# Second attention of a four-layer kernel: the exponential moves to one ScalarE instruction a head, read straight from the bank of scores

## The chip, the cores and the metric

The kernel runs on one core of a Trainium2 chip (trn2). The metric is the device time of one execution in microseconds (us). The engines are named as in the profile: PE is TensorE's matmul side and PEld its weight loads, DVE is VectorE, ACT is ScalarE, POOL is GpSimd, SP is the engine that issues most of the DMAs. A "bank" is one of the eight banks of the matmul output memory, 128 partitions by 512 fp32 columns.

## The reference, cut to what matters

Four layers follow each other; each is a cross-attention with a gated residual and then a mixture-of-experts block. x is 8 tiles (batch entries) of 128 rows by 128, the context 8 tiles of 77 rows by 128, everything in fp32. Only the second layer's attention is touched by the change. It has 16 heads of width 64 and no mask:

```
scale = HEAD_DIM ** (-0.5)
kv = context @ w_kv
k, v = jnp.split(kv, 2, axis=-1)
q = _split_heads(x @ w_q)
...
dots = jnp.einsum('bhid,bhjd->bhij', q, k) * scale
attn = jax.nn.softmax(dots, axis=-1)
out = jnp.einsum('bhij,bhjd->bhid', attn, v)
...
out = jax.nn.relu(out @ w_out1) @ w_out2
mean = jnp.mean(out, axis=-1, keepdims=True)
var = jnp.var(out, axis=-1, keepdims=True)
return (out - mean) * jax.lax.rsqrt(var + 1e-05) * gamma
```

The first and the fourth attention have a mask and are computed by the same functions of the kernel along another branch (`m.masked`).

## The kernel before, in words

Each engine has one program, in order; they meet only through semaphores. An attention (class `Attention`, functions `mha_tensor`, `mha_vector`, `mha_scalar`) is a list of slots, and every engine walks the same list and does its own part of each slot. A *step* is one of the 8 batch tiles, b0 to b7; it has four *ticks*, one for each group g of 4 heads. In the code `n == 1` is the second attention.

The slots of a tick, in order, are: **S(g)**, scores of four heads, four matmuls of 154 columns into bank 0; then one projection F of the next tile (a q, k or v half); then **T(g-2)**, four transposes of the probabilities of the group two ticks back; then **X(g)**, the exponential of this tick's group; then at times another F; then **A(g-3)**, the product with v of the group three ticks back. Tick 0 has the projections q0 and k0, tick 1 q1, tick 2 k1, and tick 3 has Z (the first output projection of the tile before, eight blocks) ahead of v0, v1 behind X, and Y (the second output projection) at its end.

Which banks these use is fixed:

```
BANK = {"S": (0,), "T": (1,), "A": (2,), "R": (3,), "Z": (3,), "Y": (3,), "F": (4, 5, 6, 7)}
```

Each bank has two counters, `filled` (raised by the matmul that ends a use) and `taken` (raised by whoever has read the use for the last time). Before PE writes a bank it waits in `fill` until the use before has been taken; PE's program is in order, so everything behind that wait waits too.

Softmax of a group before: DVE reads bank 0 for the row maxima of the four heads (L892) and again to subtract them into the tile `sc` in SBUF (L896), and that subtraction raises `taken` of bank 0. ACT then takes the exponential of all four heads in one instruction, 128 x 308, from `sc` into `pr` (L969), with the scale 1/8 folded in. One tick later DVE adds up each head's row (`add_up`, L858), inverts the sums (L862) and multiplies (`divide`, L866), which releases T. ACT also moves out of their banks the projected q (L951) and v (L944), the transposed probabilities pT (L974) and the heads' output oT (L978), in the order of the slots: in a tick q or v first, then pT, then X, then oT.

The masked branch (first and fourth attention) does it otherwise: DVE adds the mask from bank 0 into `sc` and releases the bank by that, takes the negated maximum from `sc`, and ACT runs one exponential a head from `sc`, with the maximum as bias and the row sum from its accumulator (L964).

Behind the steps stand the norm of the output, the residual and the norm of the next block; DVE does them in places written out by hand (`between_order`): for this attention they begin in b6.

Of the kernel before, what the change touches and what calls it, by code (L numbers as in the profile page):

```python
# [8 lines left out]
ALU = mybir.AluOpType  # L9
ACT = mybir.ActivationFunctionType  # L10
AX_X = mybir.AxisListType.X

B = 8
S = 128
D = 128
K = 77
H = 16
G = 4
NG = H // G
# [113 lines left out]
def build(nc, A, out):  # L133
    ctx = ExitStack()
    with ctx:
# [5 lines left out]
        def sem(name):  # L141
            if name not in sems:
                sems[name] = ctx.enter_context(nc.semaphore(name))
            return sems[name]

        P = [ctx.enter_context(nc.psum_tensor(f"bank{i}", [128, 512], F32)) for i in range(8)]
# [52 lines left out]
        sc = sb("sc", [S, NG, G, K])  # L199
        pr = sb("pr", [S, NG, G, K])  # L200
# [156 lines left out]
        def after(eng, use):  # L357

            eng.wait_ge(taken[use[0]], use[1] + 1)
# [467 lines left out]
        def mha_vector(v, c, n):  # L827
            m = attn[n]

            def project(b, j, f):  # L830
                kind, part = m.fills[f]
                use = m.use("F", f, b)
                if n == 0 and kind != "v":
                    is_k = kind == "k"
                    pair, width = 2 * part + is_k, K if is_k else S
                    owner = (b, pair - 2) if pair >= 2 else (b - 1, pair + 2)
                    if owner[0] >= (-1 if is_k else 0):
                        v.wait_ge(sem("roped"), roped_to(*owner))
                    bank = read(v, use)[:, 0:4 * width].rearrange("p (n t) -> p n t", n=4)
                    across, along = rope[pair % 2][:, 1, :, 0:width], rope[pair % 2][:, 0, :, 0:width]  # L840
                    for to, table, done in ((across, sin, sem("crossed")), (along, cos, taken[use[0]])):
                        v.scalar_tensor_tensor(to, bank, 1.0 if is_k else m.scale, table[:, 0:width].unsqueeze(1).to_broadcast([128, 4, width]),  # L842
                                               ALU.mult, ALU.mult).then_inc(done, 1)
                    v.wait_ge(sem("crossed"), turned_to(b, pair))
                    v.stream_shuffle(across, across, PARTNERS).then_inc(sem("turned"), 1)  # L845
                if n == 1 and kind == "k":

                    bank = read(v, use)
                    pair, heads = key_slot(b, part)
                    for e, done in ((0, sem("k_low")), (1, taken[use[0]])):  # L850
                        p_ = slice(64 * e, 64 * e + 64)
                        v.tensor_copy(pairs[pair % 2][p_, :, heads + e:heads + 4:2, :],
                                      bank[p_, 0:4 * K].rearrange("p (n b t) -> p b n t", n=2, b=2)).then_inc(done, 1)


            def add_up(g, b):
                v.wait_ge(sem(f"probs{n}"), NG * b + (g + 1))
                v.tensor_reduce(total[:, g, :], pr[:, g, :, :], AX_X, ALU.add).then_inc(sem(f"sum{n}"), 1)  # L858

            def invert(g, b):  # L860
                v.wait_ge(sem(f"sum{n}" if n == 1 else f"probs{n}"), NG * b + (g + 1))
                v.reciprocal(rc[:, g, :], total[:, g, :]).then_inc(sem(f"inverse{n}"), 1)  # L862

            def divide(g, b):
                v.wait_ge(sem(f"inverse{n}"), NG * b + (g + 1))
                v.tensor_tensor(pr[:, g, :, :], pr[:, g, :, :], rc[:, g, :].unsqueeze(2).to_broadcast([S, G, K]), ALU.mult)\  # L866
                 .then_inc(sem(f"weights{n}"), 1)

            def work(kind, g, b, j):
                if kind == "S":  # L870


                    use = m.use("S", g, b)
                    before = (g - 1, b) if g else (NG - 1, b - 1)
                    weights = (b, g) != (0, 0)
                    raw = read(v, use)[:, 0:G * K].rearrange("p (h k) -> p h k", h=G)
                    group = sc[:, g, :, :]
                    if m.masked:
                        bias = (bias0 if n == 0 else bias3)[:, bass.ds(b, 1), :].to_broadcast([S, G, K])
                        v.tensor_tensor(group, raw, bias, ALU.add).then_inc(taken[use[0]], 1)  # L880
                        raw = group
                    if m.masked:
                        if weights:
                            invert(*before)
                        after(v, use)
                        v.tensor_reduce(mx[:, g, :], raw, AX_X, ALU.max, negate=True).then_inc(sem(f"max{n}"), 1)  # L886
                        if weights:
                            divide(*before)
                        return
                    if weights:  # L890
                        add_up(*before)
                    v.tensor_reduce(mx[:, g, :], raw, AX_X, ALU.max).then_inc(sem(f"max{n}"), 1)  # L892
                    if weights:
                        invert(*before)
                    v.wait_ge(sem(f"max{n}"), NG * b + (g + 1))
                    v.tensor_tensor(group, raw, mx[:, g, :].unsqueeze(2).to_broadcast([S, G, K]), ALU.subtract)\  # L896
                     .then_inc(taken[use[0]], 1)
                    if weights:
                        divide(*before)
                elif kind == "N":  # L900
                    if (g, b) == (NG - 1, B - 1):
                        if n == 1:
                            add_up(g, b)
                        invert(g, b)
                        divide(g, b)
                elif kind != "X":
                    use = m.use(kind, g, b)
                    if kind == "Y":
                        bank = read(v, use)
                        if n == 1:  # L910
                            v.tensor_copy(one(yb, b), bank[:, 0:D]).then_inc(taken[use[0]], 1)
                        else:
                            v.scalar_tensor_tensor(one(arrived if n == 3 else x, b), bank[:, 0:D], tg[:, n:n + 1], one(x, b),
                                                   ALU.mult, ALU.add).then_inc(taken[use[0]], 1)

            def extra(s, tick):
                for place, stage, t in between_order(n):
                    if place == (s, tick) and stage == 0:
                        after(v, m.use("Y", 0, t))
                between_vector(v, c, n, (s, tick))  # L920
                if n == 3 and (s, tick) == (B, 2):
                    choose(v, c, 0)

            def begun():
                if n == 0:
                    loaded(v, "mask")
                    c(v.tensor_scalar(bias0[:, :, :], maskI[:, :, :], 0, NEG, ALU.is_equal, ALU.mult))
                    v.wait_ge(sem("tg"), 1)
                    v.wait_ge(sem("constants"), CONSTANTS)
                    for b in range(B):  # L930
                        after(v, uses["cx", b])

            rounds(v, m, project, work, begun, extra)

        def mha_scalar(a, n):
            m = attn[n]

            def project(b, j, f):
# [10 lines left out]
                if n == 1 and kind == "q":  # L949
                    bank = read(a, use)  # L950
                    nc.scalar.activation(qT[j][:, 4 * part:4 * part + 4, :], bank[:, :].rearrange("p (n t) -> p n t", n=4),  # L951
                                         ACT.Copy).then_inc(taken[use[0]], 1)
                if kind == "qk":
                    bank = read(a, use)
                    nc.scalar.activation(qT[j][:, 0, :], bank[:, 0:S], ACT.Identity, scale=m.scale).then_inc(sem("q_taken"), 1)
# [2 lines left out]
                    nc.scalar.activation(k3[:, :], bank[:, S:S + K], ACT.Copy).then_inc(taken[use[0]], 1)  # L958

            def work(kind, g, b, j):  # L960
                if kind == "X" and m.masked:
                    a.wait_ge(sem(f"max{n}"), NG * b + (g + 1))
                    for i in range(G):
                        last = nc.scalar.activation(pr[:, g, i, :], sc[:, g, i, :], ACT.Exp, bias=mx[:, g, i:i + 1],  # L964
                                                    accum_out=total[:, g, i:i + 1])
                    last.then_inc(sem(f"probs{n}"), 1)
                elif kind == "X":
                        after(a, m.use("S", g, b))
                        nc.scalar.activation(pr[:, g, :, :], sc[:, g, :, :], ACT.Exp, scale=m.scale).then_inc(sem(f"probs{n}"), 1)  # L969
                elif kind != "N":  # L970
                    use = m.use(kind, g, b)
                    if kind == "T":
# [846 lines left out]
```

## Time and profile before

| | |
|---|---|
| time of three runs | 707.72 us median, 703.06 to 712.85 |
| the profiled execution | 711.86 us, its span 710.1 us, so 1.8 us lie outside the span |
| busy share of the span | PE 85%, PEld 71%, DVE 56%, ACT 46%, POOL 24% |
| mean granted clock of TensorE | 0.897 of full speed |
| the second attention's steps | first scores at 203.18 us, last output projection at 324.71 us |

Busy shares are averages over stages with different limits; which engine a stage waits for is read from that stage alone. The granted clock is given as a share: 1.00 is TensorE's level of 2.4 GHz, 0.50 the one of 1.2 GHz, and a number between says that the stretch held both. A row of a timeline gives the start in us, the duration in us, the engine, the line of the kernel, the operation, what it writes <- reads with the shape, and in brackets how long the engine had been idle before it and what ended that.

### The profile page before, as it was taken

To read this page: it belongs to the slowest core of one execution; us is meant where nothing else is said; L and a number is where in the kernel's file an instruction comes from. 1 tells how busy PE (TensorE), PEld (TensorE's weight loads), DVE (VectorE), ACT (ScalarE), POOL (GpSimd) and SP (SyncE) were. 2 spreads that over 40 slices of the span, in tenths; PEclk is the share of its full clock that TensorE was granted. 3 is DMA by queue.
4 is the path that set the end of the run, shared out by engine and by line. 5 is a ranking of instruction groups with operands and counts; after the bars stand their busy time and mean duration, and the time that the engine had idled before them with its cause. 6 is when DMAs were issued, how large, how long until landed. Compare 5 with 4: busy or idle time off the path is not lost.

```text
span 710.1 us, 12871 instructions
## 1 busy us (share of the span) xinstructions
PE 604.5 (85%) x4255; PEld 502.9 (71%) x4255; DVE 398.9 (56%) x1301; ACT 327.7 (46%) x1042; POOL 171.6 (24%) x211
## 2 busy tenths in 40 slices
PE   4689999889789999987999887999998688875386
PEld 4457776769677877765998676899988455544386
DVE  4797888636656776685335646211134566686132
ACT  1267667720035554433433112533443699960264
POOL 6644353200120000112220303121200322234134
PEclk9899999989979999977999557999999799985599
DMA  7300000031099400000117000010100000000462
GB/s 221 80 1 2 2 1 1 1 119 37 9 219 210 73 1 1 1 1 0 32 45 216 15 1 0 31 31 30 59 16 0 1 1 1 1 1 30 124 191 82
DMA packets 33404, 33.55 MB, mean 47 GB/s; under 512 B 8128, under 2 KB 26940, under 8 KB 33349
## 3 DMA queue, kind: packets, MB, share of 16 engines
q1 hardware_dynamic: 31013, 29.17, 16.6%
q10 hardware_dynamic: 1472, 2.10, 1.0%
q0 software_dynamic: 864, 1.59, 0.6%
q8 instruction: 30, 0.49, 0.3%
q14 instruction: 25, 0.20, 0.1%
HBM read 22.54 MB, written 10.76 MB: 47 GB/s over the span
## 4 chain that ended last, share of the span: by engine, by line
PE 60%; DVE 19%; ACT 9%; POOL 4%; issue 4%; DMA 3%; SPq 1%; POOLq 0%; ACTq 0%; DVEq 0%
PE bank L1233 15%; PE bank L730 6%; ACT pr L964 4%; PE bank L767 4%; PE bank L705 4%; PE bank L1213 3%; PE bank L1214 3%; PE bank L1215 3%; PE bank L775 3%; PE bank L782 3%; DVE rope L842 3%; DVE xn L537 2%; DVE rope L845 2%; PE bank L713 2%; DVE stats L515 2%
## 5 line engine op out<-in xcount | busy, mean ns | idle before, releaser
L1391 DVE SCALAR_TENSOR_TENSOR x<-bank,r_cb,x 128x128 f32<-128x128 f32 x192 | 54.2, 344 | 115.2 <-PE bank L1233 114.8
L530 POOL TENSOR_TENSOR rstd<-ve,exponent 128x1 f32<-128x1 f32 (+1 forms) x56 | 34.6, 618 | 295.1 <-DVE ve L520 295.1
L964 ACT ACTIVATE pr<-sc,mx 128x77 f32<-128x77 f32 x256 | 88.4, 348 | 24.7 <-DVE mx L886 24.7
L974 ACT ACTIVATE pT<-bank 77x512 f32<-77x512 f32 x96 | 56.3, 587 | 36.2 <-PE bank L775 35.9
L775 PE MATMUL bank<-ident,pr 128*77 128x128 f32 x384 | 62.0, 287 | 5.7 <-DVE pr L866 5.5
L1300 ACT ACTIVATE hT<-bank,spare 128x512 f32<-128x512 f32 x64 | 43.1, 689 | 49.8 <-PE bank L1215 49.6
L775 PEld LDWEIGHTS bank<-ident,pr 128*77 128x77 f32 x384 | 48.3, 156 | 21.2 <-issue 17.4
L1233 PEld LDWEIGHTS bank<-we,hT 128*128 128x128 f32 x512 | 60.1, 193 | 1.9 <-DMA we<-in_L_experts 0.6
L1233 PE MATMUL bank<-we,hT 128*128 128x128 f32 x512 | 60.4, 276 | 0.4 <-DMA we<-in_L_experts 0.4
L1233 PEld LDWEIGHTS bank<-spare,hT 128*128 128x128 f32 x512 | 59.5, 192 | 1.2
L1233 PE MATMUL bank<-spare,hT 128*128 128x128 f32 x512 | 59.5, 275 | 0.0
L866 DVE TENSOR_TENSOR pr<-pr,rc 128x308 f32<-128x308 f32 x96 | 52.4, 545 | 0.1
L632 ACT ACTIVATE xnT<-bank 128x512 f32<-128x512 f32 x16 | 9.5, 596 | 90.7 <-PE bank L624 90.7
L964 ACT ACTIVATION_READ_ACCUMULATOR pr<-sc,mx 128x1 f32 x256 | 48.2, 188 | 0.0
L782 PE MATMUL bank<-pT,va 77*64 77x128 f32 x512 | 43.0, 290 | 3.4 <-ACT oT L978 3.4
L782 PEld LDWEIGHTS bank<-pT,va 77*64 77x64 f32 x512 | 27.2, 138 | 23.4 <-issue 12.8
L1213 PE MATMUL bank<-tokens_high,w_high 128*128 128x512 f32 x96 | 41.9, 436 | 0.0
L880 DVE TENSOR_TENSOR sc<-bank,bias 128x308 f32<-128x308 f32 x64 | 30.1, 470 | 17.8 <-PE bank L770 12.0
L1214 PE MATMUL bank<-tokens_low,w_high 128*128 128x512 f32 x96 | 39.2, 408 | 0.0
L1215 PE MATMUL bank<-tokens_high,w_low 128*128 128x512 f32 x96 | 38.9, 405 | 0.0
L713 PE MATMUL bank<-xnT,wide_weights 128*128 128x128 f32 x256 | 36.8, 291 | 0.0
L767 PE MATMUL bank<-pairs,qT 128*128 128x154 f32 x128 | 26.4, 332 | 11.4 <-POOL pairs L1020 4.5
(261 smaller groups left out, 1235.3 us busy)
## 6 DMA issues: line engine op xcount, KB each, us to landing
sent<-far SPq DMA_DIRECT2D x1, 8514.0 KB, 45.4
spare<-in_L_experts SPq DMA_DIRECT2D x16, 256.0 KB, 2.7
hT<-in_L_experts SPq DMA_DIRECT2D x15, 256.0 KB, 3.4
we<-in_L_experts SPq DMA_DIRECT2D x24, 128.0 KB, 2.1
wide_weights<-in_L_experts SPq DMA_DIRECT2D x1, 2048.0 KB, 10.6
pairs<-sent SPq DMA_DIRECT2D x8, 129.0 KB, 3.3
wide_weights<-in_L_xattn_w_kv ACTq DMA_DIRECT2D x2, 512.0 KB, 6.1
qT<-sent SPq DMA_DIRECT2D x6, 129.0 KB, 2.6
```

The lines of the kernel that those rows point to most:

```text
L713: last = nc.tensor.matmul(bank[:, i * S:(i + 1) * S], w[f"L{n}{kind}"][:, o:o + 128], xnT[:, b, :], start=True, stop=True)
L767: last = nc.tensor.matmul(bank[:, 2 * i * K:2 * (i + 1) * K], qT[j][:, h // 2, :], pairs[b // 2 % 2][:, b % 2, h:h + 2, :], start=True, st ...
L775: last = nc.tensor.transpose(bank[0:K, i * S:(i + 1) * S], pr[:, g, i, :], ident[:, :])
L782: last = nc.tensor.matmul(bank[p_, i // 2 * S:(i // 2 + 1) * S], va[j][:, h * 64:(h + 1) * 64], pT[g][:, i, :], start=True, stop=True)
L866: v.tensor_tensor(pr[:, g, :, :], pr[:, g, :, :], rc[:, g, :].unsqueeze(2).to_broadcast([S, G, K]), ALU.mult)\
L964: last = nc.scalar.activation(pr[:, g, i, :], sc[:, g, i, :], ACT.Exp, bias=mx[:, g, i:i + 1], accum_out=total[:, g, i:i + 1])
L974: nc.scalar.activation(pT[g][:, :, :], bank[0:K, :].rearrange("p (h t) -> p h t", h=G), ACT.Copy)\
L1213: nc.tensor.matmul(bank[:, :], w1_high[j][:, block], tokens_high[:, half, :], start=True, stop=False)
L1214: nc.tensor.matmul(bank[:, :], w1_high[j][:, block], tokens_low[:, half, :], start=False, stop=False)
L1215: last = nc.tensor.matmul(bank[:, :], w1_low[j][:, block], tokens_high[:, half, :], start=False, stop=True)
L1233: last = nc.tensor.matmul(bank[:, t * D:(t + 1) * D], h[:, nb, t * S:(t + 1) * S], we[n][j][:, offset + nb * D:offset + (nb + 1) * D], sta ...
L1391: last = v.scalar_tensor_tensor(x[:, tile, :], bank[:, t * D:(t + 1) * D], s3["cb"][:, tile, bass.ds(2 * i + j, 1)], x[:, tile, :], ALU.mu ...
```

## The change

For the second attention alone:

- q is multiplied by the scale 1/8 when ACT moves it out of its bank (Identity with a scale in the place of Copy); the number of instructions is the same.
- DVE's subtraction and its sum of the rows are gone. DVE now takes the negated maximum from bank 0, nothing else of the scores.
- ACT's exponential becomes four instructions of 128 x 77, each reading bank 0 itself, with the negated maximum as bias; each puts its row sum into `total` from the accumulator.
- `taken` of bank 0 is now raised by the fourth exponential, no longer by DVE's subtraction. DVE's inversion of the group before waits for the same count.

```
-            def add_up(g, b):
-                v.wait_ge(sem(f"probs{n}"), NG * b + (g + 1))
-                v.tensor_reduce(total[:, g, :], pr[:, g, :, :], AX_X, ALU.add).then_inc(sem(f"sum{n}"), 1)
...
             def invert(g, b):
-                v.wait_ge(sem(f"sum{n}" if n == 1 else f"probs{n}"), NG * b + (g + 1))
+                if m.masked:
+                    v.wait_ge(sem(f"probs{n}"), NG * b + (g + 1))
+                else:
+                    after(v, m.use("S", g, b))
                 v.reciprocal(rc[:, g, :], total[:, g, :]).then_inc(sem(f"inverse{n}"), 1)
...
                     if weights:
                         invert(*before)
-                    v.wait_ge(sem(f"max{n}"), NG * b + (g + 1))
-                    v.tensor_tensor(group, raw, mx[:, g, :].unsqueeze(2).to_broadcast([S, G, K]), ALU.subtract)\
-                     .then_inc(taken[use[0]], 1)
+                    if m.masked:
+                        after(v, use)
+                    v.tensor_reduce(mx[:, g, :], raw, AX_X, ALU.max, negate=True).then_inc(sem(f"max{n}"), 1)
                     if weights:
                         divide(*before)
...
                     nc.scalar.activation(qT[j][:, 4 * part:4 * part + 4, :], bank[:, :].rearrange("p (n t) -> p n t", n=4),
-                                         ACT.Copy).then_inc(taken[use[0]], 1)
+                                         ACT.Identity, scale=m.scale).then_inc(taken[use[0]], 1)
...
-                if kind == "X" and m.masked:
+                if kind == "X":
+                    use = m.use("S", g, b)
+                    scores = sc[:, g, :, :] if m.masked else P[use[0]][:, 0:G * K].rearrange("p (h k) -> p h k", h=G)
                     a.wait_ge(sem(f"max{n}"), NG * b + (g + 1))
                     for i in range(G):
-                        last = nc.scalar.activation(pr[:, g, i, :], sc[:, g, i, :], ACT.Exp, bias=mx[:, g, i:i + 1],
+                        last = nc.scalar.activation(pr[:, g, i, :], scores[:, i, :], ACT.Exp, bias=mx[:, g, i:i + 1],
                                                     accum_out=total[:, g, i:i + 1])
-                    last.then_inc(sem(f"probs{n}"), 1)
-                elif kind == "X":
-                        after(a, m.use("S", g, b))
-                        nc.scalar.activation(pr[:, g, :, :], sc[:, g, :, :], ACT.Exp, scale=m.scale).then_inc(sem(f"probs{n}"), 1)
+                    last.then_inc(sem(f"probs{n}") if m.masked else taken[use[0]], 1)
```

## Rows read from the trace of the kernel before

**Rows 1.** Windows, b1 to b5: length; busy of PE, PEld, DVE, ACT, POOL; clock.

```profile
215.44:284.86 69.42, 69.01 (x552) 55.35 (x551) 46.35 (x124) 36.69 (x87) 0.00 (x0) 1.00 0.36 66
```

**Rows 2.** Chain that ended last, step b3: start, length, what (L767 S, L730 Z).

```profile
243.44 0.53 PE bank L767 x4
...
246.41 0.72 PE bank L767 x4
...
249.04 0.72 PE bank L767 x4
...
251.31 0.72 PE bank L767 x4
...
252.12 2.02 PE bank L730 x16
...
257.30 0.53 PE bank L767 x4
```

**Rows 3.** Timeline of step b3: X(0) to X(3), and what released S(3).

```profile
245.86 0.45 ACT L969 ACTIVATE pr<-sc 128x308 f32<-128x308 f32 x1
...
249.03 0.45 ACT L969 ACTIVATE pr<-sc 128x308 f32<-128x308 f32 x1
...
250.70 0.48 DVE L896 TENSOR_TENSOR sc<-bank,mx 128x308 f32<-128x308 f32 x1
...
251.24 0.79 PE L767 MATMUL bank<-spare,qT 128*128 128x154 f32 x4
251.26 0.45 ACT L969 ACTIVATE pr<-sc 128x308 f32<-128x308 f32 x1
...
256.01 0.45 ACT L969 ACTIVATE pr<-sc 128x308 f32<-128x308 f32 x1
```

**Rows 4.** Timeline of ACT in the first attention: first and last instruction of one group.

```profile
108.41 0.36 ACT L964 ACTIVATE pr<-sc,mx 128x77 f32<-128x77 f32 x1 [1.23 <-DVE mx L886]
...
109.71 0.18 ACT L964 ACTIVATION_READ_ACCUMULATOR pr<-sc,mx 128x1 f32 x1
```

**Rows 5.** Single lines: duration in ns (min/median/max), first and last start, forms.

```profile
L951 ACT ACTIVATE qT<-bank x16: 579/597/598, 194.4 to 289.1; 128x512 f32<-128x512 f32 x16
...
L955 ACT ACTIVATE qT<-bank x8: 260/278/278, 549.0 to 613.5; 128x128 f32<-128x128 f32 x8
...
L958 ACT ACTIVATE k<-bank x8: 222/230/231, 549.2 to 613.7; 128x77 f32<-128x77 f32 x8
...
L858 DVE TENSOR_REDUCE total<-pr x32: 464/474/477, 207.3 to 317.6; 128x4 f32<-128x308 f32 x32
...
L896 DVE TENSOR_TENSOR sc<-bank,mx x32: 478/479/480, 204.4 to 315.0; 128x308 f32<-128x308 f32 x32
```

**Rows 6.** Timeline: X(0) of b0, and S(0) of b1, b6 and b7.

```profile
206.71 0.46 ACT L969 ACTIVATE pr<-sc 128x308 f32<-128x308 f32 x1
...
215.44 0.79 PE L767 MATMUL bank<-pairs,qT 128*128 128x154 f32 x4
...
284.86 0.69 PE L767 MATMUL bank<-spare,qT 128*128 128x154 f32 x4
...
300.84 0.69 PE L767 MATMUL bank<-spare,qT 128*128 128x154 f32 x4
```

**Rows 7.** Waits within 203 to 325 us: in total us, times, longest.

```profile
PE bank L767 <- DVE sc L896: 6.5, 4, 2.4
```

**Rows 8.** Windows of PE: length, busy, granted clock; and Z of b5 in the second.

```profile
290.00:294.00 4.00, 2.52 (x22) 1.00 0.00 0
294.00:298.00 4.00, 3.94 (x18) 0.57 0.03 6
...
604.00:608.00 4.00, 2.82 (x28) 1.00 0.00 0
608.00:612.00 4.00, 4.00 (x29) 0.57 0.02 6
...
294.19 3.65 PE L730 MATMUL bank<-oT,wide_weights 128*128 128x128 f32 x16
```

More of the change, by code:

```diff
@@ L881, in work @@
                         raw = group
[L882 to L892, printed above, removed]
                     if weights:
                         invert(*before)
-                    v.wait_ge(sem(f"max{n}"), NG * b + (g + 1))
-                    v.tensor_tensor(group, raw, mx[:, g, :].unsqueeze(2).to_broadcast([S, G, K]), ALU.subtract)\
-                     .then_inc(taken[use[0]], 1)
+                    if m.masked:
+                        after(v, use)
+                    v.tensor_reduce(mx[:, g, :], raw, AX_X, ALU.max, negate=True).then_inc(sem(f"max{n}"), 1)
                     if weights:
@@ L901, in work @@
                     if (g, b) == (NG - 1, B - 1):
-                        if n == 1:
-                            add_up(g, b)
                         invert(g, b)
```

## The prediction, made before the change was run

> **What bounds the kernel now.** I read the windows of the stage that is touched first, then the chain that ended last within one step, then the timeline of the same step, and only then the sizes of single lines. The windows [rows 1] are to show one thing: through steps b1 to b5 PE is busy 69.01 of 69.42 us at the full clock, while DVE is busy 46.35 and ACT 36.69. A step is 69.42 / 5 = 13.88 us of PE work without a hole. DVE's load, which the change makes lighter, costs nothing here. The chain agrees: in step b3 [rows 2] S(0) runs to 243.97, S(1) to 247.13, S(2) to 249.76, S(3) to 252.03 and the next S(0) to 257.83, all of it PE's own line of work. The timeline [rows 3] gives the second thing needed, where ACT stands: X(0) starts at 245.86, X(1) at 249.03, X(2) at 251.26, X(3) at 256.01. From the end of S(g) to the start of X(g) that is 1.89, 1.90, 1.50 and 3.98 us. X is not waiting for DVE in these steps. It stands in ACT's order behind the projections and the transposes of its tick, which PE computes after S(g). Now set X against the next scores: X(1) starts at 249.03 and PE comes to S(2) at 249.04; X(2) at 251.26 and S(3) had been started at 251.24. Today that is harmless, since DVE's subtraction has emptied bank 0 long before.
>
> **The change part by part.** *What it removes.* On DVE 32 sums of 0.474 us and 32 subtractions of 0.479 us [rows 5], 0.95 us a group and 30.5 us in all. In b1 to b5 they lie beside PE's work and bring nothing; in b6 and b7, where the norms load DVE, PE did wait for the subtraction, 6.5 us in 4 waits [rows 7].
>
> *q with a scale.* The same 16 instructions of 0.597 us. Identity with a scale is seen at 128 columns, 0.278 us, beside a Copy of 77 at 0.230 [rows 5]: 0.05 us for 51 columns more, so no surcharge for the scale. Nothing.
>
> *The longer X.* One instruction of 0.45 us [rows 3] becomes four with accumulator reads. The same form, from SBUF, takes 1.48 us a group in the first attention: 108.41 to 109.71 + 0.18 [rows 4]. From a bank it is not seen here. The nearest price below is a plain move of 77 columns out of a bank, 0.230 us [rows 5], so 4 x 0.23 = 0.92 us for a group; above, the 1.48. I take 1.48, as that row has the exponential, the bias and the accumulator. The Trainium skill (Perfetto Trace Analysis, Optimizing Scalar/DVE Operations) gives ScalarE some 93 ns of access overhead on SBUF and 51 on PSUM; by that, an estimate, a group would be 0.17 us cheaper and the sum below some 5 us smaller. No row here has the two forms side by side.
>
> *The bank held longer.* This is the part that decides. There is one bank for S, and PE's S(g+1) now waits until the fourth exponential of X(g) has read it. Behind that wait stands PE's whole program: projections, transposes, A, Z. ACT reaches X(g) as late as today, since what stands ahead of it there hangs on PE work behind S(g); the maximum (one DVE pass of 0.47 in the place of two) is ready earlier. So one tick, from the end of S(g) to the end of S(g+1), becomes: today's distance from S(g) to X(g), plus 1.48 for X, plus 0.06 from the release to PE's start (250.70 + 0.48 to 251.24 [rows 3]), plus 0.79 for S from a standing start [rows 3]; 2.33 us behind each X. The four ticks are 1.89 + 2.33 = 4.22, then 4.23, 3.83 and 6.31: 18.59 us in the place of 13.88, +4.71 a step. What used to hide X was A and a key projection behind it; what is left of them covers part of the loop and is counted, as the loop contains only what stands ahead of X.
>
> *The sum at the full clock.* b1 to b5: 5 x 4.71 = 23.6. b0: X(0) ends at 206.71 + 1.48 [rows 6], S(1) starts at 208.25, and three loops follow of 2.33 each with 1.4 (no T yet), 1.5 and 1.95 (3.98 less the Z of 2.02 [rows 2], which b0 lacks) ahead of X: S(0) of b1 at 220.1 and not 215.44, +4.6. b6 has no key projections: 18.59 less 0.53 = 18.06 against 300.84 - 284.86 = 15.98 [rows 6], +2.1. In b7 DVE's norms end the waits, X is longer by 1.03 and DVE shorter by 0.95, so some 0.1 a group, +0.3 (between -1 and +2). Together **+30.6 us**.
>
> *The clock.* PE's holes a step become 18.59 - 13.88 = 4.7 us, 1 to 1.6 us in each of three ticks in a row, so from the end of S(0) to that of S(3) PE works 8.06 us (252.03 - 243.97 [rows 2]) of 12.3. Twice the trace shows what follows a stretch with such holes: PE busy 2.52 of 4.00 us, and the next window has the clock at 0.57; busy 2.82 of 4.00 in the fourth attention, and the next has 0.57 [rows 8]. 0.57 is nearly all at 1.2 GHz. Z then took 3.65 us [rows 8] and not 2.02 [rows 2]. If this comes once a step, at S(3) and Z, it costs 1.63 + 0.7 (S(3) again at half speed) = 2.3 us, as both stand in the loop of tick 3; for b1 to b6, 6 x 2.3 = **13.8 us**. If it begins one tick earlier, S(2), k1 and a T more run at half speed, some 1.7 us more a step. The fourth attention repeats its holes each step and the clock fell once in the rows that I saw, so a fall in each step is not certain. The Trainium skill (TensorE: Matmul & The Clock Gate, A second HAM failure mode: psum-queue depth-cycling) says that PE pausing briefly and often between groups while it cycles through banks can make the clock swing between its two levels; by that rule the time is the 752 below and not 738. Rows 8 bear it out so far, in b6 alone for this stage.
>
> **The sum.** The profiled execution took 711.86 us, 4.1 above the median of the runs. The terms added to it give 711.86 + 30.6 + 13.8 = 756.3; the edit has no reason to cost another amount in another execution, so on the median 707.72 it is 752.1. I predict **752 us**. A measurement of this kernel tells about 2%, 14 us, from no change.
>
> **The rivals.** *B, the clock holds.* The loop as above, the clock stays up as in most steps of the fourth attention: 707.7 + 30.6 = 738 us. For it: the holes are no longer than 1.6 us. Against it: they come three in a row, with 8.06 of 12.3 us worked.
>
> *C, X from the bank is cheap.* At 0.92 us a group each loop is 0.56 shorter, and tick 3 falls back to PE's own 5.80 (257.83 - 252.03): 3.66 + 3.67 + 3.27 + 5.80 = 16.40, +2.5 a step. 12.6 for b1 to b5, 2.4 in b0, nothing in b6, -2 in b7: +13, 721 us, and 735 with the clock's term. Against it: the accumulator read and the bias belong to each of the four.
>
> *D, not slower: the work fits.* The mechanism is throughput. ACT gets 20 x (1.37 - 0.35) = 20 us more in b1 to b5 (starts in a row, without the overlap), 57 of 69.4, so it is not the bound, PE stays full, and DVE's relief takes back up to the 6.5 us of rows 7: 701 to 708, point 704 us. It decides from the point at which X(g) has ended before PE comes to S(g+1). In the rows X(1) would have to end 0.01 us after it starts, so it needs an X that ACT takes ahead of the tick's transposes, and the order of the slots is not changed.
>
> *E, the clock stays low through the stage.* Of a loop of 18.59 us, 4 x 1.54 are X and its release and some 4 x 0.5 the move of pT ahead of it; the other 10.4 are PE's and double: 7 x 10.4 + 30.6 more, about 811 us. Against it: Z and v give PE 4 us of dense work each step, and the clock was back after the Z of rows 8.
>
> **How the numbers follow.** A, the forecast, 0.52; B 0.30; C 0.10; D 0.05; E 0.03. The range takes in A and B: its low end is B with an X 0.2 us on the way to its lower bound, 738 less 4 x 7 x 0.2 = 732; its high end is A with a low clock that begins a tick earlier, 752 + 6 x 1.7 = 762, and the 4 us by which the profiled execution lies above the median, 766. C's lower part, D and E are left out, under 0.2. Slower by over 2% means above 722: A, B, E and most of C, 0.91. Within 2%: most of D and the rest of C, 0.07. Faster by over 2%, below 693.6: 0.02, as DVE's relief would have to give 14 us and rows 7 hold 6.5.
>
> **What will show it.** PE's waits at S (L767) should be put down to the exponential, some 1.1, 1.6, 1.6 and 0.3 us in the ticks of b1 to b5, and steps 18.6 us long or, with the clock, near 21. A group of X should span 1.48 us from first start to last accumulator read. DVE's busy time falls by 30 us. Windows over S(3) and Z show the clock near 0.55 if A is right, 1.00 if B. I am wrong if PE's S does not wait (D), if X spans about 0.9 (C), or if steps are not longer by the same amount from b1 to b5.

## The result and the profile after

The changed kernel takes 738.38 us (median of 4 runs, 735.12 to 742.79), the kernel before 706.98 beside it: a ratio of 1.0414, interval 1.0361 to 1.0468, 31.4 us slower. It lies in the predicted range (732 to 766), but not where the likeliest case put it (752): it is where case B, the same loop with the clock holding, put it (738). The profiled execution took 738.98 us with a span of 737.2.

The page's busy line of the changed kernel (busy us, share, instructions):

```profile
PE 607.2 (82%) x4255; PEld 503.8 (68%) x4255; DVE 372.4 (51%) x1237; ACT 353.8 (48%) x1266; POOL 171.8 (23%) x211
```

DVE lost 26.5 us of work (398.9 before) and ACT gained 26.1 (327.7), while the span grew by 27.1. That the last two numbers are nearly the same is a trap: the profiled execution of the kernel before came to this attention 3.7 us later (first S(0) at 203.18 us, in the changed kernel at 199.52), and the attention itself grew by 31.9 us (below).

The window of b1 to b5 of the changed kernel, from S(0) of b1 to S(0) of b6, with the columns of [rows 1]:

```profile
218.20:306.19 87.99, 70.05 (x552) 55.42 (x551) 29.99 (x85) 52.33 (x226) 0.00 (x0) 1.00 0.18 37
```

A step is 87.99 / 5 = 17.60 us and not 13.88. PE does the same work (70.05 against 69.01 in [rows 1]), now with 18 us of holes, at the full clock.

The chain that ended last in step b3 of the changed kernel (start, length, what), where [rows 2] show PE alone:

```profile
253.40 0.79 PE bank L767 x4
254.19 0.91 PE bank L713 x8
...
255.12 0.60 ACT qT L937
255.72 0.48 ACT pT L959
256.20 1.23 ACT pr L952 x8
257.43 0.04 issue
257.47 0.79 PE bank L767 x4
...
261.53 0.79 PE bank L767 x4
262.33 0.52 PE bank L719 x4
262.85 0.45 PE bank L775 x4
...
263.32 0.59 ACT pT L959
263.92 1.22 ACT pr L952 x8
...
265.18 0.79 PE bank L767 x4
265.98 1.78 PE bank L730 x16
...
269.73 1.23 ACT pr L952 x8
...
271.00 0.79 PE bank L767 x4
```

This is the loop. Between S(0) at 253.40 and S(1) at 257.47 lie a projection of PE, ACT's move of it, the move of pT, and only then the exponential that frees bank 0. PE's waits at the scores in the window of b1 to b5 (total us, times, longest), and from the timeline of b1 S(2), X(2), S(3) and the start of X(3), with what the two S waited for:

```profile
PE bank L767 <- ACT pr L952: 17.5, 15, 1.4
```

```profile
226.32 0.79 PE L767 MATMUL bank<-pairs,qT 128*128 128x154 f32 x4 [1.35 <-ACT pr L952]
...
228.61 0.31 ACT L952 ACTIVATE pr<-bank,mx 128x77 f32<-128x77 f32 x1
...
229.72 0.20 ACT L952 ACTIVATION_READ_ACCUMULATOR pr<-bank,mx 128x1 f32 x1
...
229.97 0.79 PE L767 MATMUL bank<-pairs,qT 128*128 128x154 f32 x4 [1.31 <-ACT pr L952]
...
234.42 0.32 ACT L952 ACTIVATE pr<-bank,mx 128x77 f32<-128x77 f32 x1
```

15 waits in 5 steps: three a step, as the fourth, ahead of S(0), is too short to be listed. From the end of S(2) (226.32 + 0.79) to X(2) are 1.50 us, the distance of [rows 3] to the hundredth. The group itself takes 228.61 to 229.92, 1.31 us.

### The profile page after: what moved, and what is told of

It is laid out like the page before. It is cut to its first block, busy times and chain, and to the rows that moved or that the text cites. A ratio compares the mean times of both kernels' runs of the same rounds, so it can differ in the third digit from the quotient of the medians.

```text
span 737.2 us, 13031 instructions
## 1 busy us (share of the span) xinstructions
PE 607.2 (82%) x4255; PEld 503.8 (68%) x4255; DVE 372.4 (51%) x1237; ACT 353.8 (48%) x1266; POOL 171.8 (23%) x211
## 3 DMA queue, kind: packets, MB, share of 16 engines
q0 software_dynamic: 864, 1.59, 0.6%
## 4 chain that ended last, share of the span: by engine, by line
PE 55%; ACT 17%; DVE 17%; POOL 4%; issue 4%; DMA 3%; SPq 0%; POOLq 0%; ACTq 0%; DVEq 0%
PE bank L1218 14%; ACT pr L952 9%; PE bank L730 6%; PE bank L767 5%; ACT pT L959 3%; PE bank L1198 3%; PE bank L1199 3%; PE bank L705 3%; PE bank L1200 3%; DVE rope L842 3%; PE bank L713 2%; DVE xn L537 2%; PE bank L775 2%; DVE rope L845 2%; DVE stats L515 2%
## 5 line engine op out<-in xcount | busy, mean ns | idle before, releaser
L861 DVE RECIPROCAL rc<-total 128x4 f32<-128x4 f32 x96 | 16.6, 173 | 63.9 <-PE bank L767 54.2
L767 PE MATMUL bank<-pairs,qT 128*128 128x154 f32 x128 | 25.9, 327 | 27.2 <-ACT pr L952 17.1
L767 PEld LDWEIGHTS bank<-pairs,qT 128*128 128x128 f32 x128 | 18.8, 197 | 33.2 <-ACT pr L952 20.6
L767 PE MATMUL bank<-spare,qT 128*128 128x154 f32 x128 | 27.3, 340 | 17.0 <-ACT pr L952 15.2
L952 ACT ACTIVATE pr<-bank,mx 128x77 f32<-128x77 f32 x128 | 39.3, 322 | 1.1 <-DVE mx L885 1.1
```

The costliest lines, as they stand in the source:

```text
L767: last = nc.tensor.matmul(bank[:, 2 * i * K:2 * (i + 1) * K], qT[j][:, h // 2, :], pairs[b // 2 % 2][:, b % 2, h:h + 2, :], start=True, st ...
L952: last = nc.scalar.activation(pr[:, g, i, :], scores[:, i, :], ACT.Exp, bias=mx[:, g, i:i + 1], accum_out=total[:, g, i:i + 1])
```

## The experiments

Theory H: PE's next scores wait for the exponential that holds the only bank, and the exponential stands in ACT's order behind PE work that follows the scores. Rival L: ACT's 26 us more are the time lost. Steps below are a fifth of the time from S(0) of b1 to S(0) of b6 in the profile; ratios are to the kernel before, run on the same chip.

| kernel | S(0) of b1, b6 | step us | median us | ratio | interval |
|---|---|---|---|---|---|
| before | 215.44, 284.86 | 13.88 | | 1 | |
| changed | 218.20, 306.19 | 17.60 | 738.38 | 1.0414 | 1.0361 to 1.0468 |
| copy_out | 212.00, 286.50 | 14.90 | 712.05 | 1.0035 | 0.9999 to 1.0072 |
| two_banks | 214.31, 288.06 | 14.75 | 713.48 | 1.0052 | 1.0027 to 1.0076 |
| early_x | 212.82, 286.15 | 14.67 | 710.60 | 1.0018 | 0.9990 to 1.0045 |
| short_x | 216.32, 289.18 | 14.57 | 712.84 | 1.0051 | 1.0028 to 1.0074 |
| copy_late | 212.26, 280.52 | 13.65 | 704.96 | 0.9947 | 0.9923 to 0.9972 |
| early_s3 | 209.77, 281.59 | 14.36 | 708.00 | 0.9997 | 0.9966 to 1.0028 |
| early_s3_dve | 209.11, 279.26 | 14.03 | 709.91 | 1.0023 | 0.9998 to 1.0049 |
| double_x | 227.89, 360.61 | 26.54 | 807.34 | 1.138 | 1.1325 to 1.1436 |
| before_late | 211.38, 279.74 | 13.67 | 705.67 | 0.9973 | 0.9940 to 1.0006 |
| late_s3 | 209.51, 277.78 | 13.65 | 700.89 | 0.9913 | 0.9876 to 0.9950 |

**copy_out: the bank freed by a copy.**

```
+                    else:
+                        v.tensor_copy(group, raw).then_inc(taken[use[0]], 1)
+                        raw = group
...
-                    scores = sc[:, g, :, :] if m.masked else P[use[0]][:, 0:G * K].rearrange("p (h k) -> p h k", h=G)
+                    scores = sc[:, g, :, :]
```

> The changed kernel, but DVE copies the scores from bank 0 into SBUF and frees the bank by that; the maximum and the four exponentials read the copy. ScalarE's four instructions stay, the bank is no longer held by them. Theory H (the held bank: PE's next scores wait for the fourth exponential): the hold is gone, steps b1 to b5 go back to 13.9 us, whole kernel within 1% of the kernel before, 700 to 714 us. Rival L (ScalarE's load: its busy time grew by 353.8 - 327.7 = 26.1 us and the span by 27.1): the exponentials from SBUF are even longer (1.48 us a group and not 1.31), so 738 to 744 us.

712.05 us. ACT still does four exponentials a group (357.8 us busy in all, 353.8 in the changed kernel), and 3.8 of the 4.1% are gone: L falls as the main cause. But the step is 14.90, 1.0 more than H allowed. The timeline of this run, step b4, ACT's last move of oT and Z:

```profile
266.09 0.36 ACT L962 ACTIVATE oT<-bank 128x256 f32<-128x256 f32 x1
...
266.60 2.02 PE L730 MATMUL bank<-oT,wide_weights 128*128 128x128 f32 x16 [0.94 <-ACT oT L962]
```

So the longer exponentials do have a second place on the path: oT stands behind them in ACT's order, and Z needs it.

**two_banks: two banks for the scores.**

```
+        if hidden:
+            self.BANK = dict(self.BANK, S=(0, 4), F=(5, 6, 7))
+            self.PROJECTED = self.BANK["F"]
```

> The changed kernel, but the second attention's scores alternate between banks 0 and 4, and its projections have three banks in the place of four. Theory H: the fourth exponential has a whole tick more before PE needs its bank, PE's waits at the scores go, steps near 13.9 us, 700 to 712 us, a little below the kernel before where DVE's norms used to be late (b6, b7). If three banks for the projections bind, up to 0.5 us a step more. Rival L: 738 us, as ScalarE does the same work.

713.48 us, steps 14.75. The waits at the scores are gone in b1 to b5, so H holds; the same wait of Z for oT is left, 0.9 us in the step from 244 to 258 us. The whole is just above the range that H gave: that wait was not in it, and with three banks the projections ahead of b0 once waited 5.4 us for the key copies.

**early_x: the exponential ahead of the tick's other moves.**

```
-            due("X", g, g, 0, 3)
+            due("X", g, g, 0, 1 if hidden else 3)
```

> The changed kernel, but the exponentials stand directly behind the scores in the slot list of the second attention, ahead of the tick's projection and transposes, so ScalarE takes them first. One bank for the scores as in the changed kernel. Theory H: from the end of the scores to the first exponential 0.6 us (maximum 0.47 and its release) and not 1.5 to 4.0; a tick of the loop is 0.6 + 1.31 + 0.05 + 0.79 = 2.75 us, so ticks of 3.16, 2.75, 2.75 and 5.80, a step of 14.5 us, 704 to 714 us. Rival L: 738 us.

710.60 us, steps 14.67: one bank, the same instructions, another order, and 2.9 of the 3.72 us that the change adds to a step are gone. Of the 0.8 us that are left, 0.7 stand where the loop was put, at S(2) and S(3), here of b3:

```profile
248.21 0.79 PE L767 MATMUL bank<-spare,qT 128*128 128x154 f32 x4 [0.23 <-ACT pr L952]
...
251.01 0.79 PE L767 MATMUL bank<-spare,qT 128*128 128x154 f32 x4 [0.45 <-ACT pr L952]
```

**short_x: the exponential as short as before, still from the bank.**

```
+                    if not m.masked:
+                        read(a, use)
+                        nc.scalar.activation(pr[:, g, :, :], scores, ACT.Exp).then_inc(taken[use[0]], 1)
+                        return
```

> The changed kernel with the row maximum left out of the softmax (no maximum is computed or subtracted): one exponential of 128x308 straight from the bank, some 0.43 us, frees it; DVE adds the rows up as in the kernel before. ScalarE's load is that of the kernel before, the bank is still held until the exponential, which stands behind the tick's projection and transposes. Theory H: each loop is shorter by 1.31 - 0.43 = 0.88 us: ticks of 3.16, 3.17, 2.77 and 5.80 (PE's own), a step of 14.9 us, 1.0 above the kernel before, 711 to 717 us. Rival L: 707 us or less, as ScalarE's load is as before and DVE's is lighter.

712.84 us, steps 14.57 (14.9 expected). ACT's load is that of the kernel before (326.4 us busy, 327.7 there), DVE's lighter (378.2 and 398.9), and the kernel is still slower, by 0.28 to 0.74%: the hold costs even without a longer exponential.

**double_x: the bank held twice as long.**

```
+                    for i in range(0 if m.masked else G):
+                        nc.scalar.activation(sc[:, g, i, :], scores[:, i, :], ACT.Exp, bias=mx[:, g, i:i + 1],
+                                             accum_out=unused[:, g, i:i + 1])
```

> The changed kernel with each exponential done twice, the first time into tiles that nobody reads; bank 0 is held about 1.2 us longer in each group. Theory H alone: each of the four ticks is 1.2 us longer, the step 17.60 + 4.8 = 22.4 us, the whole 738 + 7.5 x 4.8 = 774 us, the granted clock in b1 to b5 at 1.00. With the clock's term of the prediction: PE's holes are 2.2 to 2.8 us in three ticks in a row, the clock falls once a step and adds 2 us or more a step, 786 us or more, and the clock in b1 to b5 below 1.00.

807.34 us (two executions), steps 26.54 where the loop at the full clock gives 17.60 + 4 x 1.22 = 22.48. The other 4.1 us a step go with the clock: PE is busy 94.53 us for the work that took it 70.05 in the changed kernel, 4.9 us more a step, part of it beside the loop; one wait of 1.3 us for DVE, 0.3 a step, is in the 4.1 too. Windows of PE (length, busy, clock), b1 to b5 and then one stretch of b4, and its chain:

```profile
227.89:360.61 132.72, 94.53 (x551) 0.76 0.04 9
...
316.00:320.00 4.00, 2.15 (x12) 0.87 0.00 0
320.00:324.00 4.00, 1.94 (x12) 0.50 0.00 0
324.00:328.00 4.00, 4.00 (x20) 0.50 0.00 0
```

```profile
320.71 1.21 ACT sc L953 x8
321.93 1.22 ACT pr L956 x8
...
323.19 1.39 PE bank L768 x4
324.59 3.41 PE bank L731 x16
```

S(3) at 1.39 and Z at 3.41 us: this is the clock's term of the prediction, in its place, in a kernel whose bank is held 1.2 us longer in each tick.

**copy_late: oT ahead of the exponential.** copy_out with `due("X", g, g, 0, 5 if hidden else 3)`.

> The run that copies the scores out (copy_out) with the exponentials put at the end of the tick, behind the move of the heads' output oT. In copy_out a step took 14.88 us and not 13.87, as Z (the output projection, in tick 3) waited 0.94 us for the last oT, which ScalarE moved only after two groups of the longer exponentials. Theory Z (that wait is all of the 1.0 us): oT comes first, Z does not wait, steps 13.9 to 14.1 us, 1.0 x 7 less than copy_out, 703 to 707 us. Rival (ScalarE's order no longer matters, its load does): steps stay at 14.9, 712 us.

704.96 us, steps 13.65, below what was expected (13.9 to 14.1) and below the kernel before's 13.88. Z no longer waits for oT in b1 to b5: that wait was the whole of copy_out's 1.0 us, and the order gave 0.2 more.

**early_s3 and early_s3_dve.** early_x with `self.BANK = dict(self.BANK, S=(0, 3), Z=(1,), Y=(1,))`; the second also has the last oT moved by DVE.

> The run with the exponentials directly behind the scores (early_x), and the scores alternate between banks 0 and 3, while Z and Y use bank 1 beside the transposes; the projections keep their four banks. In early_x PE still waited some 0.3 and 0.5 us a step for the bank (steps of 14.65). Theory H: with the second bank those waits go; what is left late is oT ahead of Z, some 0.4 us, so steps of 14.0 to 14.4 us and 705 to 709 us. Rival L (any longer use of ScalarE costs): no better than early_x.

708.00 us, steps 14.36, as expected: S no longer waits in b1 to b5, Z waits 2.7 us for oT in 6 waits, 0.45 a step.

> early_s3, and DVE, which the change relieved by 30 us, moves the oT of the last group of a tile (one of four) in ScalarE's place. Theory H and Z together: neither the bank nor oT is late, steps of 13.9 us as in the kernel before, and b6 shorter than its 15.98 us there (14.2 in early_x): 702 to 706 us, 0.3 to 0.9% under the kernel before. Rival: DVE's key copies put oT later than ScalarE did, 708 us or more.

Steps fell to 14.03, yet the whole took 709.91 us, a miss. b6 took 14.65 us against 14.01 in early_s3, but the attention still ended no later (last Y at 318.50 and 318.83 us). The profiled span is 3.4 us longer, and that comes behind the attention, where the code is the same; why was not settled.

**before_late and late_s3: the order alone, and the change with both repairs.** before_late is the kernel before with the exponential at the end of the tick; late_s3 is early_s3 with it there.

> The kernel before, unchanged but for the place of the exponential at the end of the tick (control for copy_late, which is 0.5% under the kernel before with steps of 13.63 us). If that gain is the order of the slots alone, this takes 704 to 706 us and its steps are 13.6 us. If it comes from the row sums that DVE no longer makes, this stays at 707 to 710 us, or is slower, as its sums and its inversion wait for the later exponential.

705.67 us, steps 13.67: the order alone gives the shorter steps (also the 0.2 us of copy_late), and 0.27% that the interval does not part from nothing. So copy_late's gain cannot be put down to the softmax.

> The changed softmax (straight from the bank, no copy) with the two things that the runs so far found: the scores alternate between banks 0 and 3 (Z and Y in bank 1), so the bank's hold has a tick to spare, and the exponentials stand at the end of the tick, behind the move of oT, so that Z is not late. Theories H and Z: steps of 13.6 to 13.8 us as in copy_late (13.63), DVE lighter by another 0.48 us a group, which only b6 and b7 can use: 702 to 706 us, equal to copy_late (704.96) or up to 2 us under it. Rival: with the exponential in the next tick the bank is held into the scores after next, or the transposes wait for Z or Y in the shared bank: 708 us or more.

700.89 us, 0.87% under the kernel before (0.50 to 1.24%), below the 702 to 706 that were expected, and the best version found. Against before_late, which has the order alone (705.67), it is 4.8 us lower; the two intervals overlap a little, so the size of what is not the order's is known only roughly. Its window of five steps' length:

```profile
209.00:278.00 69.00, 69.00 (x560) 55.88 (x561) 30.09 (x86) 56.40 (x228) 0.00 (x0) 1.00 0.36 76
```

PE has no hole, with ACT busy 56.40 us, more than the 52.33 in the changed kernel's 87.99. b6 takes 12.80 us against 15.98 before and 14.15 in before_late. S(3) of b6 in before_late, copy_late and late_s3, in this order:

```profile
288.32 0.79 PE L767 MATMUL bank<-spare,qT 128*128 128x154 f32 x4 [1.59 <-DVE sc L896]
...
288.31 0.79 PE L767 MATMUL bank<-spare,qT 128*128 128x154 f32 x4 [0.79 <-DVE sc L879]
...
284.73 0.79 PE L769 MATMUL bank<-spare,qT 128*128 128x154 f32 x4
```

The wait for DVE, busy there with the norms, is what b6 got rid of. The run copy_late, with one bank, a lighter DVE and the bank freed ahead of the maximum, halves it. Whether the rest is DVE's relief or the second bank, no run parts: the kernel before was not run with two banks.

## Why the prediction was right, and where it was wrong

- **PE waits for the exponential; ACT reaches it as late as before.** Right: the waits are there, some 0.8, 1.4 and 1.3 us a step and next to nothing ahead of S(0) (1.1, 1.6, 1.6 and 0.3 were forecast, the last not in line with the forecast's own tick 3, 6.31 less the 5.80 of PE's work). From the end of S(2) to X(2) are 1.50 us as read from [rows 3]. copy_out, two_banks and early_x each take the hold or its length away and with it most of the loss.
- **The longer X, 1.48 us.** Mis-sized: 1.31, from the bank. I took the SBUF row as nearest [rows 4]. The difference, 0.17 us for four instructions, is 0.042 each, and four ticks of 0.17 are 0.68 us a step. The Trainium skill (Perfetto Trace Analysis, Optimizing Scalar/DVE Operations) gives ScalarE an access overhead of ~93 ns on SBUF and ~51 on PSUM. An estimate from that is 93 - 51 = 42 ns an instruction, and the trace agrees.
- **The loop of 18.59 us.** 17.60. Beside those 0.68, tick 3 is 0.32 shorter: from the end of S(3) to X(3) 234.42 - 230.76 = 3.66 and not 3.98, as Z now starts with the end of S and takes 1.78 us, where [rows 2] have 0.08 and 2.02. Together the missing 0.99.
- **The sum at the full clock, +30.6 us.** The attention, from its first S(0) (203.18 before, 199.52 after) to its last Y (324.71 and 352.94), is 153.42 - 121.53 = 31.9 us longer, the medians 31.4 apart. That the total comes within 1.3 us of the forecast is luck, as its terms miss in both directions. b0 gave 18.68 - 12.26 = 6.4 (4.6 forecast), b1 to b5 87.99 - 69.42 = 18.6 (23.6), b6 20.03 - 15.98 = 4.0 (2.1), and b7 with the end 26.72 - 23.87 = 2.85 (0.3). b6 is over by the clock's term, below, and the 15.98 of the kernel before already held a wait of 1.5 us and a fall of the clock ([rows 8]), which a loop at the full clock was set against; in b0 and b7 the clock was low for stretches in both kernels, and I did not part them further.
- **The clock, +13.8 us: this is the step that failed.** "If this comes once a step, at S(3) and Z": in b1 to b5 it came in none, and there the term, 11.5 of the 13.8 us, measured nothing. It came in b6, where tick 3 took 326.22 - 317.44 = 8.78 us against 5.82 in b3, 3.0 more; but b6 of the kernel before had such a fall too. Windows of PE of the changed kernel, one each of b3 and b4, then three of b6, and from the timeline the Z of b6's tick 3:

```profile
260.00:264.00 4.00, 2.52 (x24) 1.00 0.00 0
...
276.00:280.00 4.00, 2.64 (x25) 1.00 0.02 6
...
312.00:316.00 4.00, 2.64 (x28) 1.00 0.00 0
316.00:320.00 4.00, 2.69 (x15) 0.59 0.00 0
320.00:324.00 4.00, 4.00 (x17) 0.55 0.02 4
```

```profile
318.63 3.62 PE L730 MATMUL bank<-oT,wide_weights 128*128 128x128 f32 x16
```

2.52 of 4.00 us busy stood ahead of a fall in [rows 8] and stands here without one. Two windows were too few to rest the likeliest case on; the rows of the fourth attention, whose holes came each step and whose clock fell once in its steps from 564 to 624 us, spoke for B, and I gave that too little. double_x shows that the mechanism can come: with the bank held 1.2 us longer the clock fell in every step. What decides it for shorter holes stays open. The length of the last hole alone does not: ahead of S(3) of b6 PE stood for 1.48 us in the kernel before and the clock fell behind it, in before_late for 1.59 us and it stayed at 1.00 through b6. One execution of each kernel was profiled, so what the clock did in b1 to b5 of the others is not seen. The Trainium skill (TensorE: Matmul & The Clock Gate, A second HAM failure mode: psum-queue depth-cycling) reports a kernel whose PE idles briefly and often between groups of matmuls, so that the clock swings between its two levels. That shows in double_x (0.76 on average) and not in b1 to b5 of the changed kernel (1.00).
- **DVE's 30 us.** Its busy time fell by 26.5 us. The forecast added up single durations, and in the rows of step b3 they overlap: the sum starts at 244.00 and lasts 0.47 us, the maximum behind it starts at 244.39.
- **Rivals.** B, the clock holding, is what b1 to b5 did. C had its direction (X from the bank is cheaper) and not its size (0.92 against 1.31). D, that ScalarE's work fits, fell for this change, but late_s3 shows that it does fit: ACT is busy 56.40 of 69.00 us there (D had 57 of 69.4), and what cost was the order and the bank.

## What to carry to other kernels

When the reader of a bank changes, follow the new reader's place in its engine's order: the bank is held not for the length of the read alone but for everything that stands ahead of it there, and if that hangs on the engine that waits for the bank, the two make a loop whose length is a sum over both engines. A second bank or another place in the order removes such a loop or shortens it at no cost in work; here the same work took 738 us and, with both, 701. That an engine's added busy time equals the growth of the span (26.1 and 27.1 us) proves nothing: copy_out kept all of the first and gave back nearly all of the second.

## What was not expected of the hardware

An exponential of 128 x 77 with its accumulator read starts the next one 0.30 us later from a bank (228.61 to 229.51 for three) and 0.34 from SBUF (259.33 to 260.36 for three, in copy_out). PE kept its full clock through 88 us with a hole of some 0.8 to 1.4 us at three of four ticks, and lost it in every step of double_x, where the bank was held 1.2 us longer.
